# A vision-transformer tower on one core: gate and up projections share one block, six tiles of the down projection move on, and the last stage starts inside the layers' draining steps

## The chip, the cores and the metric

The kernel runs on one core of one Trainium2 chip. The metric is the device time of one execution in microseconds (us); less is better. Within the core five engines run their own instruction streams and wait for each other through semaphores: PE (matrix products and transposes; "PEld" is its loading of weights), DVE (elementwise and reductions), ACT (activation functions, copies, conversions), POOL (small elementwise work and reductions over partitions) and SP (which issues DMA transfers).

## The reference, cut to what matters

64 images of 64 tokens, 256 features, f32; the rows are held as 32 tiles of 128 tokens.

```
h = patches @ W + b
h = h + attention(layernorm(h))
x = act_qdq(layernorm(h))                   # one scale for the whole array
gate = act_qdq(x @ w_gate.T); up = act_qdq(x @ w_up.T)
sig  = fixed_qdq_u16(sigmoid(gate))
gate = act_qdq(gate * sig)                  # its scale needs max|gate*sig| over everything
h = h + act_qdq(gate * up) @ w_down.T       # and this one max|gate*up|
x = layernorm(h)
x = x + global_latent_attn(rmsnorm(x)); x = x + local_gqa_attn(rmsnorm(x)); h = h + x
x2, p2 = |h|^2, |prototypes|^2
w = softmax(-sqrt(max(x2 + p2 - 2 h @ prototypes.T, 0)) / t);  top 2 of 32, renormalised
out = h + sum over the two: w * (A[i] @ (B[i] @ layernorm(h)) + bias[i])
```

(The last two lines work on layernorm(h) throughout.) Every act_qdq divides by one scale that is the largest absolute value of a whole array over 32767, so no element of the next step can be rounded before the last element of this one is known. These are the places where the program has to stop and gather.

## The kernel before, in words

The program is a row of phases, each in a block of its own; at a block's end all engines meet at a barrier. In order: patch embedding with the first attention, `gate_phase`, `up_phase`, `mix_phase`, `down_phase`, `layer_phase` (both modes of the second attention), `experts_phase`. There is no planner: each engine's order is what the code writes out. `over` runs a step function for t = 0, 1, ...: a few steps written singly, then a hardware loop, then `depth` draining steps in which no new tile enters; a stage that works on tile t - lag asks `has(lag)`.

The feed-forward part works on 48 chunks of 128 x 512 (8 groups of tokens x 6 slices of 768 features). In `gate_phase` PE makes a chunk (four products into one of six banks of PSUM), ACT copies it to SBUF, and DVE takes its absolute maximum (L1117). At the block's end the maxima become the scale. `up_phase` then does this for each chunk: PE makes the up chunk (L1224); ACT turns the gate chunk into whole numbers (L1243), copies the up chunk to a row buffer (L1248), which SP stores to DRAM (L1214), and takes the sigmoid (L1237); DVE takes the up chunk's maximum (L1272), rounds the sigmoid (L1278), multiplies gate by sigmoid (L1282), and takes the absolute maximum of the product (L1287). `mix_phase` reads the up rows back in 24 pieces of 128 x 1024, three buffers deep (L1334); ACT makes whole numbers of both factors (L1352, L1353), DVE multiplies and takes the maximum (L1379, L1384). `down_phase` takes 32 tiles: DVE scales and rounds (L1465), ACT takes the rounding constant off again (L1433), PE makes six products (L1444), DVE adds the result to `h_all` (L1470). While it runs, SP loads the layers' tables.

`layer_phase` first sets up: constants on POOL and DVE, norm weights multiplied into the projections, two of its matrices fused on PE; SP loads the experts' tables meanwhile. Then a pipeline of 64 steps (32 tiles in each mode) with 8 draining steps, t = 64 to 71, and 8 banks of PSUM (sc has four; hy, xq, pj, ao one each). `experts_phase` has its own set-up (prototype norms), then 32 steps with 8 draining: DVE takes a tile's statistics (L1753), POOL makes the scale, ACT normalises, PE turns the tile and compares it with the prototypes, DVE picks the best two, PE turns the shares (L1599) and applies the first maps (L1606), widens the shares (L1615) and applies the second maps (L1625), and SP stores the tile. A tile passes `turn_x` and `compare` in step n + 2, `turn_shares` and `first_maps` in step n + 5, the second maps in step n + 6.

## Time and profile before

| what | value |
|---|---|
| median of 3 runs | 1273.58 us (1273.23 to 1275.64) |
| the profiled execution's own time | 1271.99 us |
| its span (first to last instruction) | 1270.2 us |
| busy over the span | PE 87%, DVE 78%, ACT 54%, POOL 26% |

The blocks begin and end at: gate 351.7 to 452.2, up 452.5 to 560.2, mix 560.5 to 622.0, down 622.2 to 712.2, layers 712.5 to 1092.8, experts 1093.1 to the end. In rows of the timeline the first number is the start, the second the duration; successive instructions of one engine overlap by about 0.1 us, so the step from one start to the next, not the duration, is what an instruction costs a busy engine. Square brackets give the idle time of the engine before the instruction and what ended it. In rows of windows each engine's busy us stands with its number of instructions; PEclk is the granted TensorE clock as a share of the full one, so 0.50 is 1.2 GHz and 1.00 is 2.4 GHz.

### The profile page before, as it was taken

Reading aid. Unit: us, or ns where it says so; the run is one execution under the profiler, and the core shown is the slowest. Engines: PE = TensorE matmul, PEld = TensorE weight load, DVE = VectorE, ACT = ScalarE, POOL = GpSimd, SP = SyncE. Lnnn points to the kernel's source line nnn. Section 1 sums busy time; section 2 is a strip of 40 time slices with the busy share of each in tenths; the row PEclk is TensorE's granted clock in tenths of the full one; section 3 lists DMA queues with packets and bytes.
Section 4 is the critical chain, followed back from the end, with each engine's and each line's share of the span. In section 5 each row is a group of like instructions: output and inputs, shape, how many; then the busy total and the mean of one; then the engine's idle time right before and its main releaser. Section 6 shows DMA issues by size and latency. Waiting matters only on the chain. (4 is left out here: it accounts for less than half of the span.)

```text
span 1270.2 us, 29086 instructions
## 1 busy us (share of the span) xinstructions
PE 1101.2 (87%) x8044; PEld 775.1 (61%) x8044; DVE 988.9 (78%) x3120; ACT 690.8 (54%) x1717; POOL 329.7 (26%) x1024
## 2 busy tenths in 40 slices
PE   6999999999879999910399589999999999699998
PEld 4788878887734443300288445555555555599997
DVE  3899999998524479989733489999999998677774
ACT  1344344434334378869433177787877778444442
POOL 0124434433000000000000144444444443344340
PEclk9999999999789999965599799999999999799999
DMA  5111111110000023348300100000000000000000
GB/s 198 41 49 38 37 44 42 37 37 13 1 0 1 0 83 125 124 151 254 119 1 0 40 2 1 0 0 0 2 2 0 0 0 1 2 26 25 25 29 30
DMA packets 23720, 50.17 MB, mean 40 GB/s; under 512 B 3536, under 2 KB 8688, under 8 KB 23664
## 3 DMA queue, kind: packets, MB, share of 16 engines
q1 hardware_dynamic: 23664, 49.51, 11.6%
q8 instruction: 25, 0.41, 0.1%
q14 instruction: 31, 0.25, 0.1%
HBM read 32.72 MB, written 16.78 MB: 39 GB/s over the span
## 5 line engine op out<-in xcount | busy, mean ns | idle before, releaser
L1444 PE MATMUL down_out<-ffn_down,down_whole 128*128 128x256 f32 x384 | 86.3, 387 | 79.7 <-ACT down_whole L1433 79.7
L1444 PEld LDWEIGHTS down_out<-ffn_down,down_whole 128*128 128x128 f32 x384 | 73.9, 194 | 92.5 <-ACT down_whole L1433 80.6
L322 PE MATMUL patch_hy<-patch_w_patch,patch_patches 128*128 128x256 f32 x384 | 99.1, 412 | 8.1 <-DMA identity<-in_identity 7.4
L759 PE MATMUL layer_pj<-ffn_gate,layer_xT 128*128 128x384 f32 x256 | 101.1, 518 | 4.4 <-ACT layer_xT L829 4.4
L1224 PE MATMUL up_prod<-x_all,ffn_up 128*128 (+1 forms) x192 | 89.6, 607 | 5.3 <-PEq L1079 1.7
L451 ACT ACTIVATE patch_probs<-patch_probs 128x512 f32<-128x512 f32 x64 | 40.4, 630 | 95.1 <-DVE patch_probs L577 95.1
L322 PEld LDWEIGHTS patch_hy<-patch_w_patch,patch_patches 128*128 128x128 f32 x384 | 76.1, 205 | 24.2 <-DMA identity<-in_identity 7.4
L1148 PE MATMUL gate_prod<-x_all,ffn_gate 128*128 (+1 forms) x192 | 84.0, 594 | 0.0
L1117 DVE TENSOR_REDUCE gate_peaks<-gate (+1 forms) x48 | 32.9, 686 | 55.7 <-ACT gate L1171 55.7
L1224 PEld LDWEIGHTS up_prod<-x_all,ffn_up 128*128 128x128 f32 x192 | 34.2, 189 | 60.6 <-issue 38.6
L835 ACT ACTIVATE layer_probs<-layer_sc 128x512 f32<-128x512 f32 x128 | 69.5, 595 | 2.4 <-PE layer_sc L781 0.8
L426 ACT COPY patch_v_diag<-patch_v_rows 64x32 f32<-64x32 f32 x128 | 27.9, 218 | 70.1 <-PE patch_ao L361 62.5
L361 PEld LDWEIGHTS patch_ao<-patch_v_diag,patch_probsT 128*128 128x128 f32 x512 | 64.0, 197 | 2.6 <-ACT patch_probsT L446 0.6
L1625 PE MATMUL experts_yb<-experts_a_maps,experts_lowT 128*128 128x256 f32 x256 | 63.8, 392 | 0.0
L1606 PE MATMUL experts_first<-experts_xT,experts_b_maps 128*128 128x128 f32 x512 | 63.4, 278 | 0.0
L1433 ACT ACTIVATE down_whole<-down_magic 128x768 f32<-128x768 f32 x32 | 26.9, 843 | 66.5 <-DVE down_magic L1465 66.5
L1148 PEld LDWEIGHTS gate_prod<-x_all,ffn_gate 128*128 128x128 f32 x192 | 36.2, 192 | 42.8 <-issue 42.8
L759 PEld LDWEIGHTS layer_pj<-ffn_gate,layer_xT 128*128 128x128 f32 x256 | 43.8, 191 | 30.1 <-ACT layer_xT L829 5.5
L361 PE MATMUL patch_ao<-patch_v_diag,patch_probsT 128*128 128x34 f32 x512 | 61.6, 277 | 0.3 <-ACT patch_probsT L446 0.3
L1606 PEld LDWEIGHTS experts_first<-experts_xT,experts_b_maps 128*128 128x128 f32 x512 | 60.9, 195 | 0.2
L937 POOL TENSOR_TENSOR layer_sumsq<-layer_sumsq,layer_half_eps 128x20 f32<-128x20 f32 x64 | 18.4, 288 | 160.7 <-ACT layer_guess L872 160.7
L1470 DVE SCALAR_TENSOR_TENSOR h_all<-down_out,scales,h_all 128x256 f32 (+1 forms) x32 | 15.5, 484 | 54.2 <-PE down_out L1444 54.2
(239 smaller groups left out, 2989.3 us busy)
## 6 DMA issues: line engine op xcount, KB each, us to landing
patch_patches<-in_patches SPq DMA_DIRECT2D x32, 384.0 KB, 3.0
up_rows_dram<-up_up_rows SPq DMA_DIRECT2D x48, 256.0 KB, 2.0
x_all<-up_rows_dram SPq DMA_DIRECT2D x24, 512.0 KB, 4.5
out<-experts_result SPq DMA_DIRECT2D x32, 128.0 KB, 1.7
patch_w_patch<-in_w_patch SPq DMA_DIRECT2D x1, 768.0 KB, 4.6
patch_ffn_raw<-in_ffn_gate SPq DMA_DIRECT2D x1, 768.0 KB, 7.5
patch_ffn_raw<-in_ffn_up SPq DMA_DIRECT2D x1, 768.0 KB, 8.8
patch_ffn_raw<-in_ffn_down SPq DMA_DIRECT2D x1, 768.0 KB, 10.2
```

The source lines that it names most:

```text
L322: mm = pe.matmul(hy[:, 0:D], patches[:, s, c], w_patch[:, c], start=c == 0, stop=c == PC - 1)
L361: mm = pe.matmul(ao[:, at:at + 2 * (HD + 1)], probsT[:, s, t, img * P:(img + 1) * P], v_diag[:, s, img, t % 2].rearrange("p g d -> p (g d) ...
L426: nc.scalar.copy(v_diag[par * SEQ:(par + 1) * SEQ, s, img, :, par, 0:HD], v_rows[img * SEQ:(img + 1) * SEQ, s, par * 32:par * 32 + 32].rea ...
L451: nc.scalar.activation(part, part, ACT.Exp, scale=scale).then_inc(exp_done, 1)
L759: mm = pe.matmul(pj[:, 0:QKV], xT[:, s, c], w_qkv[late][:, c], start=c == 0, stop=c == KC - 1)
L835: nc.scalar.activation(probs[:, s, 2 * rl:2 * rl + 2], sc[:, 2 * rl:2 * rl + 2, 0:2 * P], ACT.Exp, scale=scale).then_inc(exp_done, 1)
L1117: nc.vector.tensor_reduce(keep["gate_peaks"][:, oc, bass.ds(g, 1)], gate[:, oc, bass.ds(g * GROUP, GROUP)], AX.X, ALU.max, apply_absolute_ ...
L1148: mm = pe.matmul(prod[:, oc], w_gate[:, c, oc * P:(oc + 1) * P], x_all[:, bass.ds(g * TPG, TPG), c * P:(c + 1) * P], start=c == 0, stop=c ...
L1224: mm = pe.matmul(prod[:, oc], w_up[:, c, oc * P:(oc + 1) * P], x_all[:, bass.ds(g * TPG, TPG), c * P:(c + 1) * P], start=c == 0, stop=c == ...
L1444: mm = pe.matmul(out[:, s, 0:D], whole[:, s, c], w_down[:, c], start=c == 0, stop=c == FC - 1)
L1606: mm = pe.matmul(first[:, cols], b_maps[:, c, cols], xT[:, r, c], start=c == 0, stop=c == KC - 1)
L1625: mm = pe.matmul(yb[:, 0:D], lowT[:, s, c * P:(c + 1) * P], a_maps[:, c], start=False, stop=c == LOW // P - 1)
```

## The change: what it does

- **One block for gate and up** (`gate_up_phase`, L1458 of the changed kernel). The gate chunk's peak is taken as a maximum and a minimum (L1630, L1631) in place of one absolute maximum. PE goes from the last gate chunk straight to the first up chunk, without a barrier. The up part is written out in full, 48 chunks. Multiplying and taking the maximum are one DVE instruction, `tensor_tensor_reduce` (L1682), on the negated product; since gate times sigmoid is largest in size either at the largest gate value or among the negative ones, the positive side comes from one number, the largest gate value (`silu_top`). Every sixth gate chunk is made whole by DVE (L1671) and not by ACT. There are four row buffers for the stores, and SP reads the first piece of each of mix's six slices back during groups 2 to 7.
- **mix** finds these six pieces loaded and has six row buffers; its chain of scales has one step more.
- **down** does 26 of the 32 tiles' products (`NOW`), in loops of two and not of four. The other six are only rounded and converted (`LATE_TILES`), after the last `add`. Their products and sums stand in the layers' steps 0 to 5 (`late_product`, L1137; `late_sum`, L1352). The layers' set-up (`prepare`, POOL's constants, the fused matrices) is done inside down, and ACT loads the layers' function table at its end.
- **The experts run in the layers' block.** Their steps 0 to 5 stand behind the layers' draining steps t = 66 to 71 (`FIRST`), engine by engine, on the banks that the layers leave (pj, xq, ao, sc, hy); the set-up on DVE stands in the layers' step 34; SP loads the experts' tables once the layers' first output is made.

```diff
-def over(eng, step, counts, depth, peel, unroll=2, ring=2):
+def over(eng, step, counts, depth, peel, unroll=2, ring=2, begin=0, tail=None):
...
+        if tail:
+            tail(t)
...
+        FIRST = total + 2
+        def beyond(eng, step, ring):
+            def tail(t):
+                n = t - FIRST
+                if n >= 0:
+                    step(n, n // 2, n % ring, lambda lag: lag <= n, lambda lag: False)
+            def rest():
+                over(eng, step, (TILES,), BEYOND, BEYOND_PEEL, 4, ring, total + DEPTH - FIRST)
+            return tail, rest
...
+            sp.wait_ge(y_done, 1)
             load(sp, ahead)
             sp.wait_ge(ahead["sem"], ahead["loads"])
...
+            def late_product(n):
+                bank = (ao, hy)[n % 2]
+                wait_for(pe, late_added, n - 1)
+                for c in range(FC):
+                    mm = pe.matmul(bank[:, 0:D], late_whole[:, n, c], w_ffn_down[:, c], start=c == 0, stop=c == FC - 1)
+                mm.then_inc(late_done, 1)
...
+                if isinstance(t, int) and t < LATE_TILES:
+                    late_product(t)
...
+            tail, rest = beyond(pe, tensor_of(pe), 4)
+            over(pe, step, counts, DEPTH, PEEL, 4, 2, 0, tail)
+            rest()
...
+                    sp.wait_ge(prod_done, CHUNKS + FC * (q + 1))
+                    sp.dma_start(back[:, q], keep["up_dram"][:, first, 0:2 * GROUP]).then_inc(loaded[q], 16)
+            for q in range(4):
+                sp.wait_ge(stored[q], 16 * CHUNKS // 4)
         @block.gpsimd
...
+            def up_group(g):
+                for oc in range(FC):
+                    if isinstance(g, int) and g == 0:
+                        pe.wait_ge(gate_kept, FC * (NG - 1) + oc + 1)
+                    wait_for(pe, up_peaked, after(g, FC * (g - 1) + oc + 1))
+                    product(g, oc, w_up)
...
+            def keep_up(m):
+                oc = m % FC
+                wait_for(act, prod_done, CHUNKS + m + 1)
+                wait_for(act, stored[m % 4], 16 * (m // 4))
+                nc.scalar.copy(up_rows[:, m % 4], prod[:, oc]).then_inc(up_kept, 1)
...
+            def sigmoid(m):
+                if m % FC or not m:
+                    wait_for(act, gate_ready, m + 1 - (m - 1) // FC if m else 1)
+                else:
+                    wait_for(act, own_gate_ready, m // FC)
+                wait_for(act, sig_whole, m - 1)
...
-            def step(g, i, s, has, late):
-                for oc in range(FC):
-                    if has(0):
-                        up_peak(g, oc)
-                    behind(whole_sigmoid, g, oc, 1, has)
-                    behind(gated_peak, g, oc, 2, has)
-                    behind(multiply, g, oc, 1, has)
...
+            def peaks(g, oc):
+                wait_for(dve, gate_kept, FC * g + oc + 1)
+                chunk = gate[:, oc, bass.ds(g * GROUP, GROUP)]
+                nc.vector.tensor_reduce(keep["gate_peaks"][:, oc, bass.ds(g, 1)], chunk, AX.X, ALU.max)
+                nc.vector.tensor_reduce(gate_lows[:, oc, bass.ds(g, 1)], chunk, AX.X, ALU.min).then_inc(peaked, 1)
...
+            def whole_gate(m):
+                g, oc = divmod(m, FC)
+                wait_for(dve, gated, m - 3)
+                nc.vector.tensor_scalar(gate_int[:, m % 4], gate[:, oc, g * GROUP:(g + 1) * GROUP], sc[:, 3:4], None, ALU.mult).then_inc(own_gate_ready, 1)
+            def whole_sigmoid(m):
+                wait_for(dve, sig_ready, m + 1)
+                wait_for(dve, gated, m - 2)
+                nc.vector.tensor_scalar(sig_int[:, m % 3], sig[:, m % 2], 65536.0, 65535.0, ALU.mult, ALU.min).then_inc(sig_whole, 1)
+            def minus_product(m):
+                g, oc = divmod(m, FC)
+                wait_for(dve, sig_whole, m + 1)
+                nc.vector.tensor_tensor_reduce(gate[:, oc, g * GROUP:(g + 1) * GROUP], gate_int[:, m % 4], sig_int[:, m % 3], -1.0, 0.0,
+                                               ALU.mult, ALU.max, keep["silu_peaks"][:, oc, g:g + 1]).then_inc(gated, 1)
+            for m in range(CHUNKS + 2):
+                if m < CHUNKS:
+                    up_peak(m)
+                if m + 1 < CHUNKS and (m + 1) % FC == 0:
+                    whole_gate(m + 1)
+                if 1 <= m <= CHUNKS:
+                    whole_sigmoid(m - 1)
...
+            for u in range(1, UNITS):
                 for oc in range(FC):
-                    wait_for(sp, up_ready, FC * u + oc - 2)
-                    sp.dma_start(up_rows[:, oc % 3], keep["up_dram"][:, oc, bass.ds(u * UNIT, UNIT)]).then_inc(loaded[oc % 3], 16)
...
+    NOW = TILES - LATE_TILES
...
+            for n in range(LATE_TILES):
+                act.wait_ge(rounded, NOW + n + 1)
+                nc.scalar.activation(late_whole[:, n].rearrange("p c t -> p (c t)"), magic[:, n % 2].rearrange("p c t -> p (c t)"),
+                                     ACT.Copy, bias=-MAGIC).then_inc(whole_ready, 1)
+            nc.scalar.preload_act_table_set("natural_log_exp_and_others")
...
+            def prepare(k):
+                if k == 1:
+                    nc.vector.memset(kz[:], 0.0)
+                    nc.vector.memset(v_diag[:], 0.0)
+                    nc.vector.memset(ones[:], 0.0).then_inc(set_up, 1)
...
                 if has(1):
                     add(t - 1, 1 - s)
-            over(dve, step, (TILES,), 1, 4, 4)
+                if isinstance(t, int) and 1 <= t <= 3:
+                    prepare(t)
+            over(dve, step, (NOW,), 1, 4)
+            for n in range(NOW, TILES):
+                round_out(n, n % 2)
+            dve.wait_ge(fused, 1)
+            for c in range(KC):
+                nc.vector.tensor_scalar(w_qkv[0][:, c, D:QKV], kv[:, c * P:(c + 1) * P], w_norm[0][:, c:c + 1], None, ALU.mult)
```

On DVE, the up part, two successive chunks before (`up_prod` is the bank of PSUM, `gate` the array in SBUF that holds first gate and then its product with the sigmoid):

```order
L1272 TENSOR_REDUCE up_peaks<-up_prod 128x1 [waits up_kept]
L1278 TENSOR_SCALAR up_sig_int<-up_sig 128x512 [waits up_sig_ready]
L1287 TENSOR_REDUCE silu_peaks<-gate 128x1 [waits up_gated]
L1282 TENSOR_TENSOR gate<-up_gate_int,up_sig_int 128x512 [waits up_sig_whole]
L1272 TENSOR_REDUCE up_peaks<-up_prod 128x1 [waits up_kept]
```

The same place now (`wide_` is the merged block):

```order
L1665 TENSOR_REDUCE up_peaks<-wide_prod 128x1 [waits wide_up_kept]
L1676 TENSOR_SCALAR wide_sig_int<-wide_sig 128x512 [waits wide_sig_ready]
L1682 ISA gate,silu_peaks<-wide_gate_int,wide_sig_int 128x512 [waits wide_sig_whole]
L1682 ISA silu_peaks 128x1
L1665 TENSOR_REDUCE up_peaks<-wide_prod 128x1 [waits wide_up_kept]
```

Four instructions over 512 columns for each chunk became three, and a short one that writes the 128 maxima; and the multiplication of a chunk now comes one turn later than the rounding of its sigmoid, where before it stood in the same turn.

On DVE, the end of down and the start of the layers' block, now:

```order
L1900 SCALAR_TENSOR_TENSOR h_all<-down_out,scales,h_all 128x256 [waits down_down_done]
L1895 TENSOR_SCALAR x_all<-gate,scales 128x768 [waits down_whole_ready] x6
L1939 TENSOR_SCALAR ffn_gate<-down_kv,layer_w_norm_global 128x128 [waits down_fused]
L1939 TENSOR_SCALAR ffn_gate<-down_kv,layer_w_norm_global 128x128
L1805 UNCONDITIONAL_BRANCH
L1347 UNCONDITIONAL_BRANCH [waits barrier_Pool_Activation_PE_DVE_SP_release]
```

Before, the last of 32 adds stood directly ahead of the barrier; six roundings now stand between.

On PE, the draining steps t = 68 to 71 of the layers, now (`layer_hy<-layer_w_out_local` is a layer tile's output product, `experts_` are the experts' operands in the layers' banks):

```order
L742 MATMUL layer_pj<-identity,experts_xn 128x128 [waits experts_consts_ready,experts_xn_ready]
L742 MATMUL layer_pj<-identity,experts_xn 128x128
L750 MATMUL layer_xq<-experts_protos,experts_xT 128x32 [waits layer_qkt_ready,experts_xt_ready]
...
L1187 MATMUL layer_ao<-layer_probs,layer_v_diag 32x128 [waits layer_at_ready,layer_v_ready,layer_exp_done]
...
L1198 MATMUL layer_hy<-layer_w_out_local,layer_aT 128x256 [waits layer_out_steps,layer_at_ready]
...
L742 MATMUL layer_pj<-identity,experts_xn 128x128 [waits experts_xt_ready,experts_xn_ready]
...
L757 MATMUL layer_pj<-identity,experts_shares 128x128 [waits experts_xt_ready,experts_share]
L765 MATMUL layer_ao<-experts_xT,experts_b_maps 128x128 [waits layer_at_ready]
```

Before, all rows of L742 to L765 (there L1585 to L1606) stood behind the layers' last output product and a barrier; now the first tile's turn and comparison stand ahead of the last layer tiles' mixing, so PE waits for the experts' `xn` and `xT` in front of layer work.

## Rows read from the trace of the kernel before

**Rows 1.** Windows, the up block and the experts' block.
```profile
452.50:560.20 107.70, 89.56 (x192) 34.23 (x192) 103.53 (x197) 88.29 (x145) 0.35 (x1) 0.94 0.30 117
1093.10:1270.20 177.10, 168.09 (x1316) 151.74 (x1316) 123.91 (x712) 71.99 (x224) 63.33 (x192) 0.96 0.07 24
```

**Rows 2.** Timeline, up block, one chunk's turn on DVE and ACT.
```profile
540.84 0.71 DVE L1272 TENSOR_REDUCE up_peaks<-up_prod 128x512 f32 x1
541.07 0.72 ACT L1243 ACTIVATE up_gate_int<-gate,scales 128x512 int16 x1 [0.31 <-DVE gate L1282]
541.44 0.44 DVE L1278 TENSOR_SCALAR up_sig_int<-up_sig 128x512 uint16<-128x512 f32 x1
541.70 0.56 ACT L1248 COPY up_up_rows<-up_prod 128x512 f32<-128x512 f32 x1
541.78 0.70 DVE L1287 TENSOR_REDUCE silu_peaks<-gate  x1
542.17 0.72 ACT L1237 ACTIVATE up_sig<-up_gate_int,scales 128x512 f32<-128x512 int16 x1
542.37 0.70 DVE L1282 TENSOR_TENSOR gate<-up_gate_int,up_sig_int 128x512 int16 x1
...
542.97 0.71 DVE L1272 TENSOR_REDUCE up_peaks<-up_prod 128x512 f32 x1
```

**Rows 3.** Timeline, from the last gate chunk to the first up chunks.
```profile
450.89 0.59 ACT L1171 COPY gate<-gate_prod 128x512 f32<-128x512 f32 x1 [1.13 <-PE gate_prod L1148]
...
452.51 10.97 PE L1224 MATMUL up_prod<-x_all,ffn_up 128*128 128x512 f32 x25 [1.66 <-PEq L1079]
...
454.04 0.72 ACT L1243 ACTIVATE up_gate_int<-gate,scales 128x512 int16<-128x512 f32 x1 [2.56 <-DVE scales L1267]
...
456.83 1.28 ACT L1237 ACT_TABLE_LOAD   x1
```

**Rows 4.** Timeline, the last up chunk's peak, and mix's first conversion.
```profile
555.73 0.71 DVE L1272 TENSOR_REDUCE up_peaks<-up_prod 128x512 f32 x1
...
562.24 0.15 DVE L1373 TENSOR_TENSOR scales<-mix_top,scales 128x1 f32<-128x1 f32 x1
564.34 1.15 ACT L1352 ACTIVATE mix_up_int<-x_all,scales 128x1024 int16<-128x1024 f32 x1 [8.07 <-DMA x_all<-up_rows_dram]
```

**Rows 5.** Timeline, down: the first product, the first and the last add.
```profile
625.45 10.75 PE L1444 MATMUL down_out<-ffn_down,down_whole 128*128 128x256 f32 x39 [79.73 <-ACT down_whole L1433]
...
630.41 0.48 DVE L1470 SCALAR_TENSOR_TENSOR h_all<-down_out,scales,h_all 128x256 f32<-128x256 f32 x1 [5.36 <-PE down_out L1444]
630.82 0.61 DVE L1465 TENSOR_SCALAR down_magic<-gate,scales 128x768 f32<-128x768 f32 x1
631.46 0.84 ACT L1433 ACTIVATE down_whole<-down_magic 128x768 f32<-128x768 f32 x1 [5.33 <-DVE down_magic L1465]
...
711.74 0.48 DVE L1470 SCALAR_TENSOR_TENSOR h_all<-down_out,scales,h_all 128x256 f32<-128x256 f32 x1 [2.00 <-PE down_out L1444]
```

**Rows 6.** Timeline, POOL's first instruction in the gate block and its first product in the layers.
```profile
357.39 0.38 POOL L1098 PARTITION_ALL_REDUCE gate_top<-gate_top  x1 [9.94 <-issue]
...
721.54 0.19 POOL L915 TENSOR_TENSOR layer_small<-layer_mean_var,layer_pair_factor 128x2 f32<-128x2 f32 x1 [8.67 <-issue]
```

**Rows 7.** Windows, the layers' first steps, their draining, and the experts' first steps.
```profile
726.00:746.00 20.00, 14.04 (x103) 7.44 (x102) 16.42 (x62) 10.27 (x31) 9.82 (x35) 0.93 0.00 1
1078.00:1093.00 15.00, 9.88 (x133) 6.23 (x132) 9.56 (x25) 7.16 (x21) 0.00 (x0) 1.00 0.00 1
1093.00:1108.00 15.00, 9.18 (x39) 7.36 (x40) 10.03 (x75) 6.87 (x20) 8.71 (x29) 0.54 0.01 2
```

**Rows 8.** Timeline, the experts' first statistics and first maps of tiles 0 and 1.
```profile
1094.75 0.42 DVE L1753 BATCH_NORM_STATS2 experts_stats<-h_all 128x6 f32<-128x256 f32 x1
...
1105.43 2.96 PE L1606 MATMUL experts_first<-experts_xT,experts_b_maps 128*128 128x128 f32 x16
...
1109.71 1.95 PE L1606 MATMUL experts_first<-experts_xT,experts_b_maps 128*128 128x128 f32 x16
```

More of the change, by code:

```diff
@@ L65, in over @@
     for kind, count in enumerate(counts):
[L66 removed]
+        for t in range(max(done, begin), done + peel):
             single(t)
@@ L1065, in step @@
                     rope(t - 2, s, (r + 2) % 4, late(2))
+                if isinstance(t, int) and t < LATE_TILES:
+                    late_sum(t)
                 if has(6):
                     divide(t - 6, s)
-            over(dve, step, counts, DEPTH, PEEL, 4, 4)
+            over(dve, step, counts, DEPTH, PEEL, 4, 4, 0, tail)
+            rest()
 GROUP = 512
@@ L1155, in step @@
                 if has(1):
-                    product(t - 1)
+                    gate_group(t - 1)
             over(pe, step, (NG,), 1, 2)
+            over(pe, lambda t, i, s, has, late: up_group(t), (NG,), 0, 2)
         @block.scalar
@@ L1445, in step @@
                 mm.then_inc(down_done, 1)
-            over(pe, step, (TILES,), 0, 4, 4)
+                if isinstance(n, int) and n == 3:
+                    pe.wait_ge(ahead["sem"], ahead["loads"])
+                    for c in range(KC):
+                        mm = pe.matmul(kv[:, c * P:(c + 1) * P], w_kv_down[:, c * P:(c + 1) * P], w_kv_up[:, :], start=True, stop=True)
+                    mm.then_inc(fused, 1)
+            over(pe, step, (NOW,), 0, 4)
         @block.vector
```

1047 lines of the change are left out of this document (523 added, 524 removed).

## The prediction, on record before the change was run

> **What bounds the kernel now.** I read the windows of the blocks first, then the timeline inside each block that the change touches, because the blocks have different limits and the shares of the whole span hide that. In the up block DVE is busy 103.5 of 107.7 us and PE only 89.6; in the experts' block PE is busy 168.1 of 177.1 [rows 1]. One chunk's turn in the up block shows that nothing waits on DVE: the four instructions start at 540.84, 541.44, 541.78 and 542.37 and the next turn at 542.97, so they cost 0.60 + 0.34 + 0.59 + 0.60 = 2.13 us, and 48 of these are the block. ACT needs 2.13 less the 0.31 that it waits, 1.82, of which 0.10 overlaps when it is pressed: 1.72 [rows 2]. PE needs one chunk's time: ACT's copy of a gate chunk takes 0.59 and waits 1.13 for PE, together 1.72 [rows 3]. So PE and ACT both stand at 1.72 behind a DVE at 2.13. Down is PE's: 31 tiles from 630.41 to 711.74 are 2.62 us each [rows 5]. Between the blocks an engine's pipeline empties and fills, and there PE falls to half clock.
>
> **The up part.** Per chunk DVE loses the reduction of 0.59 us and gets the second row of the fused instruction, and a sixth of a conversion. That conversion is priced as the sigmoid's rounding, 0.34, so 0.06 per chunk; ACT loses a sixth of its 0.63 and comes to 1.62 [rows 2]. The trace has no DVE instruction that multiplies and reduces in one. From below it costs the multiplication alone, 0.60; from above the two that it replaces, 1.19. It reads two int16 operands over 512 columns as the multiplication does, which is the nearest row, so I take 0.60, and 0.15 for its second row, which writes 128 values. DVE: 0.60 + 0.34 + 0.06 + 0.75 = 1.75 us, just above PE. A turn now starts at about 458.0: ACT's last gate copy ends at 451.5 [rows 3], the two reductions take 1.2 us, the chain of scales was 1.5 us long (452.51 to 454.04, [rows 3]) and gets two steps of about 0.2, ACT's table load of 1.28 now stands ahead of the first chunk, with two one-column instructions at 0.25, and ACT converts and copies for 1.1. PE meanwhile fills six banks without the 1.66 us of barrier [rows 3] and is never late. The last chunk's peak comes at 458.0 + 47 x 1.75 = 540.3 and not at 555.73 [rows 4]; the rest of the block, 4.5 us before (555.7 to 560.2), loses two reductions, so it ends at 543.5. **Gain 16.7 us.** Bounds: if DVE gets under PE, PE's 48 chunks from 450.9 end at 533.5 and the block about 538, a gain of 22; if the fused instruction costs 1.19 and its second row 0.06, a turn is 2.19 and the block ends 4 us later than now. The 48 added minimum reductions hide under PE, which is busy all through the gate part, and cost 0.6 us after the last chunk, counted above. SP's six loads back sit between stores; the transfer share was 0.30 in this block [rows 1], so they find room.
>
> The Trainium skill has a rule that speaks against this: "Vector Engine (DVE) Microarchitecture Reference", section "7. Points that are easy to get wrong", says that its instruction form of two SBUF sources with an accumulator runs at half throughput when the sources aren't bf16. Here the sources are int16, in SBUF. The row shows the plain multiplication at 0.60 us a chunk [rows 2], and no run here shows the form with an accumulator. By that rule the instruction would take twice 0.60, the turn 2.26, and nothing would be gained; by the row, 16.7.
>
> **mix.** The first conversion starts at 564.34 because a load ends then; the scales are ready at 562.4 [rows 4]. With the piece loaded it starts when the scales do, one step of 0.2 us later. **Gain 1.75.** Its loop stays DVE's.
>
> **down.** Six tiles fewer are 6 x 2.62 = 15.7 us less PE. Against it: the six roundings now stand behind the last add, and ACT converts each (0.84, overlapping: about 0.75); with the rounding ahead of the first, the add and the table load of 1.28 that is 0.4 + 0.6 + 6 x 0.75 + 1.28 + 0.5 for the fused weights and the barrier = 7.3, where 0.8 stood (711.74 to 712.5) [rows 5]. So 6.5 lost. The set-up in steps 1 to 3 is 1.5 and 0.9 us of DVE ahead of a rounding that has 0.6 us to spare (ACT's conversion ends at 632.3, the second tile's product begins near 633.0, [rows 5]): 1.4 lost; the fused matrices on PE 0.7; shorter loops 0.5. It comes to 15.7 - 9.1. **Gain 6.5**, between 4 and 9.
>
> **The layers' start.** The set-up of 4 us is gone from it, but POOL decided before: its first product came 8.67 us after its memsets, while the statistics that it uses were long there, and "issue" means that it waited for nothing in the profile. In the gate block its first instruction came 5.65 us after the block's start at 351.7 [rows 6]. POOL's kind of instruction changes at both places, and at the same places after the change. So the first product comes 5.7 to 8.7 us after the block begins, and before it was 9.0: a gain of 0.3 to 3.4. PE makes the first two late tiles in that time (at half clock, since it has been idle: the first tile in down took 4.96, 625.45 to 630.41, [rows 5]). The other four cost 10.5 us of PE in steps where it is idle 6.0 of 20 us [rows 7], so about 3.5 stays. **Gain 0**, within 3. In "GPSIMD Engine Reference", section "2.1 Instruction dispatch", the Trainium skill puts the first call of a newly loaded kernel at about 6 us with no instruction in the profile; by that price POOL would start at the earlier of the two times, and the sum would be about 1 us lower.
>
> **The junction.** In the last 15 us of the layers DVE is idle 5.4 and PE 5.1; in the 15 after it DVE has 10.0 us of work and PE runs at 0.54 of its clock [rows 7]. The set-up takes 1.6 (1093.1 to the first statistics at 1094.75), then the first tile needs 10.7 us through five engines to its first maps at 1105.43, which take 2.96 at half clock where the second tile's take 1.95 [rows 8]. After the change DVE's 10.0, less the set-up of 1.6 that moves to step 34, less the 5.4 of idle time that it fills, leave it busy until 1095.8; a tail of 1.7 for shares, turn and copy, then first maps of 2.4, between the two clocks: the first tile's end at 1099.9 and not 1108.4. **Gain 8.5.** Bounds: nothing overlaps but barrier and set-up, 2; all but the last step does, 12. After the second tile PE is the limit at one step as now, so the lead is kept to the end. The set-up's 1.6 in step 34 falls on DVE, where it takes at most as much off the gain.
>
> **Sum.** 16.7 + 1.75 + 6.5 + 0 + 8.5 = 33.5. The span of 1270.2 becomes 1236.7, the run 1271.99 becomes 1238.5; the median is 1.6 above the profiled run, so 1240.
>
> **Rivals.**
> - Fusing gains nothing, because the instruction costs like the two it replaces (or twice the multiplication): the up part gives back 21 to 24 us, 1262. For it: two operands and a reduced result in one pass is more than any DVE row here does. Against: reductions and multiplications each run at 0.60 for 512 columns [rows 2].
> - The junction gives only its lower bound: PE and ACT run in order, and the experts' first turn and comparison stand ahead of the last layer tiles' mixing, so that each drained step waits for a chain through POOL. 1246.5. For it: DVE is already busy 9.6 of 15 us there [rows 7].
> - DVE gets under PE: 1235.
> - Other side: the fused instruction is so slow that it eats all. The price is 33.5 / 48 = 0.70 us per chunk more than 0.75, so from 1.45 us on the kernel is slower; at 1.8 it is 1257 + 33 = 1290. For it: it is the one operation with no row at all. Against: that is more than a multiplication, a reduction and the short row one after another, 1.34.
>
> **How the numbers follow.** Forecast with the parts' own bounds, 1233 to 1246: 0.58; DVE under PE, 0.10; the junction at its lower bound, 0.14; fused at the cost of two, 0.13; slower, 0.03; no change to measure (0.2%, about 2.5 us, which is what a measurement here can tell), 0.02. The range of 1229 to 1257 leaves out the cases with a fused instruction at the cost of two and beyond, and little else. Faster 0.95, same 0.02, slower 0.03.
>
> **What would show it.** DVE's step in the up part: 1.75 or less, against 2.2; PE without idle time from the last gate chunk on, for at least six up chunks. mix's first conversion right behind the scales. In down 26 adds 2.62 apart and some 7 us from the last to the next block. POOL's first product 6 to 9 us after that. The first tile's first maps near 1099 less what was gained earlier, that is some 6 us after the layers' last residual add. It would be wrong if DVE's step is over 1.9, if ACT with its sigmoid becomes the limit of the up part, or if the layers' draining steps grow by as much as the experts' start moves ahead.

## The result and the profile after

The changed kernel takes 1238.07 us (median of 4 runs, 1235.98 to 1239.6), beside 1273.4 before: ratio 0.9722, 95% interval 0.9697 to 0.9748. The forecast was 1240. The profiled execution has a span of 1237.6 us for 1270.2, so 32.6 us have to be found. The stretches below run from one event of the timeline to the next, the same events in both kernels.

| stretch | before | after | change | forecast |
|---|---|---|---|---|
| start to ACT's last gate copy | 450.89 | 450.41 | -0.5 | 0 |
| to mix's first reduction (up part) | 109.64 | 89.21 | -20.4 | -16.7 |
| to mix's first conversion | 3.81 | 2.07 | -1.7 | -1.75 |
| to down's first reduction (mix) | 57.90 | 57.90 | 0 | 0 |
| to the layers' block (down) | 90.3 | 82.8 | -7.4 | -6.5 |
| to the layers' first output (L1046, now L1419) | 41.2 | 46.2 | +5.0 | 0 |
| to the add of t = 66 | 321.6 | 320.6 | -1.0 | 0 |
| to the end of tile 1's first maps (junction) | 36.35 | 29.85 | -6.5 | -8.5 |
| to the end | 158.5 | 158.5 | 0 | 0 |

Reductions here are those on DVE; a stretch ends where the event of its row starts, the junction with the end of the maps. Up to ACT's last gate copy the kernels of most runs below are the same, and it still falls anywhere between 447.3 and 451.2 in their traces, so the 0.5 us of the first row are no effect.

The sum came within 2 us of the measured time by luck, because errors cancel: the up part gave 3.7 us more than forecast, down 0.9, and two stretches forecast as unchanged 1.5; the layers' start took 5 us that were forecast as nothing, and the junction gave 2.0 less.

**The up part.** Timeline of the changed kernel, one turn; these rows answer to [rows 2].

```profile
502.82 0.72 ACT L1593 ACTIVATE wide_gate_int<-gate,scales 128x512 int16<-128x512 f32 x1
502.96 0.43 DVE L1676 TENSOR_SCALAR wide_sig_int<-wide_sig 128x512 uint16<-128x512 f32 x1
503.30 0.68 DVE L1682 CUSTOM_DVE_ANT_0 gate<-wide_gate_int,wide_sig_int 128x512 f32<-128x512 int16 x1
503.43 0.58 ACT L1588 COPY wide_magic_x<-wide_prod 128x512 f32<-128x512 f32 x1
503.90 0.73 ACT L1602 ACTIVATE wide_sig<-wide_gate_int,scales 128x512 f32<-128x512 int16 x1
503.91 0.08 DVE L1682 DVE_READ_ACCUMULATOR2_ANT silu_peaks<- 128x1 f32 x1
504.04 0.69 DVE L1665 TENSOR_REDUCE up_peaks<-wide_prod 128x1 f32<-128x512 f32 x1
504.52 0.72 ACT L1593 ACTIVATE wide_gate_int<-gate,scales 128x512 int16<-128x512 f32 x1
```

The fused instruction starts at 503.30, its second row at 503.91 and the next instruction at 504.04: 0.61 and 0.13 us, where the multiplication alone was 0.60. The 0.13 is not what the second row costs: the reduction at 504.04 takes the chunk that ACT's copy had only just finished (503.43 and 0.58 us). Where the copy is ready in time, the second row and the reduction start together, and DVE's turn is 1.55 us:

```profile
507.69 0.69 DVE L1665 TENSOR_REDUCE up_peaks<-wide_prod 128x1 f32<-128x512 f32 x1
...
509.24 0.08 DVE L1682 DVE_READ_ACCUMULATOR2_ANT silu_peaks<- 128x1 f32 x1
509.24 0.68 DVE L1665 TENSOR_REDUCE up_peaks<-wide_prod 128x1 f32<-128x512 f32 x1
```

ACT goes from conversion to conversion in 1.70 us without a gap; in every sixth turn, where DVE converts, ACT needs 1.09 and DVE 1.95. Six turns on DVE are about 1.95, 1.55, 1.55, 1.66, 1.70 and 1.70 us, so ACT paces about half of them and DVE the others. From the first up peak at 457.39 to the 48th the mean turn is 1.67 us:

```profile
450.21 82.56 PE L1532 MATMUL wide_prod<-x_all,ffn_up 128*128 128x512 f32 x192
...
457.39 0.69 DVE L1665 TENSOR_REDUCE up_peaks<-wide_prod 128x1 f32<-128x512 f32 x1 [3.05 <-ACT wide_magic_x L1588]
...
536.08 0.69 DVE L1665 TENSOR_REDUCE up_peaks<-wide_prod 128x1 f32<-128x512 f32 x1
...
541.69 1.15 ACT L1745 ACTIVATE mix_up_int<-x_all,scales 128x1024 int16<-128x1024 f32 x1 [4.42 <-DVE scales L1768]
```

PE starts the up chunks with no wait (450.21), where [rows 3] showed 1.66 us, and makes all 48 without one, 1.72 us each. That is more than DVE's mean turn: the peaks trail PE's chunks by 5.5 us at the start and by 3.3 at the end. So PE is now the slowest of the three engines, by 0.05 us a chunk. mix's first conversion now waits for the scales and not for a load [rows 4].

**Down's end and the layers' start.** Timeline of the changed kernel; its last row is the layers' first output, and the row in a fence of its own is the same of the kernel before.

```profile
675.14 0.48 DVE L1900 SCALAR_TENSOR_TENSOR h_all<-down_out,scales,h_all 128x256 f32<-128x256 f32 x1 [2.00 <-PE down_out L1868]
...
676.18 4.64 ACT L1858 ACTIVATE x_all<-x_all 128x768 f32<-128x768 f32 x6 [4.24 <-DVE x_all L1895]
...
680.84 1.28 ACT L1860 ACT_TABLE_LOAD   x1
682.38 1.28 ACT L1223 ACT_TABLE_LOAD   x1 [0.26 <-PEq L1805]
682.42 5.16 PE L1137 MATMUL layer_ao<-ffn_down,x_all 128*128 128x256 f32 x12 [7.32 <-PEq L1805]
...
690.07 0.18 POOL L1305 TENSOR_TENSOR layer_small<-layer_mean_var,layer_pair_factor 128x2 f32<-128x2 f32 x1 [89.51 <-issue]
...
692.24 0.44 PE L1144 MATMUL layer_xq<-identity,layer_xn 128*128 128x128 f32 x2 [2.07 <-DVE x_all L1372]
...
728.61 0.41 DVE L1419 TENSOR_TENSOR x_all<-x_all,layer_hy 128x256 f32 x1
```

```profile
753.68 0.41 DVE L1046 TENSOR_TENSOR x_all<-x_all,layer_hy 128x256 f32 x1
```

The tail is 7.28 us from the last add to the next block (forecast 7.3). Its table load on ACT, the last work ahead of the barrier, buys nothing: the layers' own program loads the same table again at 682.38, when ACT has no other work until 692.71. No run leaves the first load out. POOL's first product comes 7.65 us after the block's start, and the first late product on PE takes about 5 us at half clock, both inside the forecast's bounds [rows 5, 6]. But from POOL's first product to the first output it is 38.5 us now and was 32.1 (721.54 to 753.68): with the late products in them these steps are 6.4 us longer. The run e3 shows below that 1.7 of the 6.4 belong to PE's clock in this execution.

**The junction.** Windows of the changed kernel over the layers' last steps (columns as in [rows 7]), and PE's rows in them.

```profile
1061.00:1065.00 4.00, 2.49 (x32) 1.88 (x33) 3.67 (x19) 1.88 (x6) 2.15 (x6) 1.00 0.00 0
1065.00:1069.00 4.00, 1.82 (x11) 1.37 (x10) 3.54 (x22) 1.56 (x5) 2.11 (x7) 1.00 0.00 0
1069.00:1073.00 4.00, 3.54 (x18) 3.10 (x17) 2.82 (x20) 2.48 (x8) 1.58 (x7) 0.55 0.03 6
1073.00:1077.00 4.00, 4.00 (x26) 3.81 (x25) 2.80 (x20) 1.30 (x5) 1.67 (x5) 0.59 0.00 0
```

```profile
1068.35 1.10 PE L1198 MATMUL layer_hy<-layer_w_out_local,layer_aT 128*128 128x256 f32 x4 [1.72 <-DVE x_all L1419]
...
1071.79 3.62 PE L765 MATMUL layer_ao<-experts_xT,experts_b_maps 128*128 128x128 f32 x16
...
1077.15 1.95 PE L765 MATMUL layer_ao<-experts_xT,experts_b_maps 128*128 128x128 f32 x16
```

DVE is the full engine in the first two windows (3.5 to 3.7 of 4 us), PE waits for it, and after 1.82 busy us of 4 PE is granted half clock (0.55, 0.59) just before the first maps come: 3.62 us, where tile 1's take 1.95. The first maps start at 1071.79, ahead of the layers' last residual add (1072.91): that add now comes 23.7 us after the add of t = 66, where it came after 17.1, since the experts' first work stands in front of it.

### The profile page after: what moved, and what is told of

The parts are those of the page before. It is cut to its first block and busy times, and to the rows that moved or that the text cites. A ratio compares the mean times of both kernels' runs of the same rounds, so it can differ in the third digit from the quotient of the medians.

```text
span 1237.6 us, 28760 instructions
## 1 busy us (share of the span) xinstructions
PE 1091.7 (88%) x8044; PEld 777.2 (63%) x8044; DVE 996.4 (81%) x3180; ACT 682.5 (55%) x1713; POOL 327.6 (26%) x1025
## 5 line engine op out<-in xcount | busy, mean ns | idle before, releaser
L1868 PE MATMUL down_out<-ffn_down,x_all 128*128 128x256 f32 x312 | 71.1, 391 | 70.6 <-ACT x_all L1852 70.6
L1868 PEld LDWEIGHTS down_out<-ffn_down,x_all 128*128 128x128 f32 x312 | 60.2, 196 | 81.7 <-ACT x_all L1852 71.9
L1532 PE MATMUL wide_prod<-x_all,ffn_gate 128*128 (+1 forms) x192 | 83.9, 594 | 0.0
L1532 PE MATMUL wide_prod<-x_all,ffn_up 128*128 (+1 forms) x192 | 82.6, 592 | 0.0
L1532 PEld LDWEIGHTS wide_prod<-x_all,ffn_up 128*128 128x128 f32 x192 | 36.5, 190 | 45.9 <-issue 44.5
L765 PE MATMUL layer_ao<-experts_xT,experts_b_maps 128*128 128x128 f32 x512 | 64.1, 280 | 0.0
L786 PE MATMUL layer_hy<-experts_a_maps,experts_lowT 128*128 128x256 f32 x256 | 63.8, 392 | 0.0
L1532 PEld LDWEIGHTS wide_prod<-x_all,ffn_gate 128*128 128x128 f32 x192 | 36.2, 192 | 42.7 <-issue 42.7
L765 PEld LDWEIGHTS layer_ao<-experts_xT,experts_b_maps 128*128 128x128 f32 x512 | 61.4, 196 | 0.2
L1247 ACT COPY layer_v_diag<-layer_v_rows 64x32 f32<-64x32 f32 x256 | 54.7, 214 | 4.6
L1630 DVE TENSOR_REDUCE gate_peaks<-gate (+1 forms) x48 | 32.9, 685 | 28.3 <-ACT gate L1569 28.3
```

Of the source, the lines that this page charges most:

```text
L765: mm = pe.matmul(first[:, cols], b_maps[:, c, cols], xT[:, r, c], start=c == 0, stop=c == KC - 1)
L786: mm = pe.matmul(yb[:, 0:D], lowT[:, s, c * P:(c + 1) * P], a_maps[:, c], start=False, stop=c == LOW // P - 1)
L1247: nc.scalar.copy(v_diag[par * SEQ:(par + 1) * SEQ, s, img, :, par * HD:(par + 1) * HD], v_rows[img * SEQ:(img + 1) * SEQ, r, par * 32:par ...
L1532: mm = pe.matmul(prod[:, oc], w[:, c, oc * P:(oc + 1) * P], x_all[:, bass.ds(g * TPG, TPG), c * P:(c + 1) * P], start=c == 0, stop=c == KC ...
L1630: nc.vector.tensor_reduce(keep["gate_peaks"][:, oc, bass.ds(g, 1)], chunk, AX.X, ALU.max)
L1868: mm = pe.matmul(out[:, s, 0:D], whole[:, s, c], w_down[:, c], start=c == 0, stop=c == FC - 1)
```

## The experiments

Each starts from the changed kernel. "To mix" is from the scale's reduction on POOL to mix's first conversion (88.7 us in the changed kernel); "junction" is from the add of t = 66 to the end of tile 0's first maps (26.2; before the change 33.1). "The add" of a layer's step is the residual add into `h_all`. In brackets behind a time stand its ratio to the kernel before and the 95% interval. The changed kernel's interval is 0.9697 to 0.9748; those of e3 to e8 and of e10 overlap it, and e2 is a single run. For these the times alone decide little, and the readings rest on the stretches of the traces. e1, e9 and e11 lie clear of it.

**e1: the fused instruction taken apart.**

```diff
-                nc.vector.tensor_tensor_reduce(gate[:, oc, g * GROUP:(g + 1) * GROUP], gate_int[:, m % 4], sig_int[:, m % 3], -1.0, 0.0,
-                                               ALU.mult, ALU.max, keep["silu_peaks"][:, oc, g:g + 1]).then_inc(gated, 1)
+                nc.vector.scalar_tensor_tensor(gate[:, oc, g * GROUP:(g + 1) * GROUP], gate_int[:, m % 4], -1.0, sig_int[:, m % 3],
+                                               ALU.mult, ALU.mult).then_inc(gated, 1)
+                nc.vector.tensor_reduce(keep["silu_peaks"][:, oc, g:g + 1], gate[:, oc, g * GROUP:(g + 1) * GROUP], AX.X, ALU.max)
```

> The changed kernel with the fused instruction taken apart again: a negated multiplication (scalar_tensor_tensor) and a maximum, everything else of the merged block kept. My theory, that the up part gained because one instruction costs DVE little more than the multiplication: DVE's turn becomes 0.60 + 0.34 + 0.06 + 0.59 + 0.60 = 2.19 us where it is now 1.67 on the mean, so mix's first conversion comes 47 x 0.52 = 24 us later, near 566, and the kernel takes about 1262. Rival, that the gain came from putting the blocks together (no barrier, PE never idle, ACT relieved of a sixth of its conversions): under 5 us are lost, 1243 or less.

Measured: 1261.43 us (ratio to before 0.990, 0.9882 to 0.9918). Its timeline, from one up peak to the next:

```profile
522.59 0.70 DVE L1665 TENSOR_REDUCE up_peaks<-wide_prod 128x1 f32<-128x512 f32 x1
523.19 0.43 DVE L1676 TENSOR_SCALAR wide_sig_int<-wide_sig 128x512 uint16<-128x512 f32 x1
523.52 0.69 DVE L1688 TENSOR_REDUCE silu_peaks<-gate 128x1 f32<-128x512 f32 x1
524.12 0.70 DVE L1682 SCALAR_TENSOR_TENSOR gate<-wide_gate_int,wide_sig_int 128x512 f32<-128x512 int16 x1
524.72 0.70 DVE L1665 TENSOR_REDUCE up_peaks<-wide_prod 128x1 f32<-128x512 f32 x1
...
565.62 1.15 ACT L1752 ACTIVATE mix_up_int<-x_all,scales 128x1024 int16<-128x1024 f32 x1 [7.75 <-DVE scales L1775]
```

A turn is 2.13 us, as before the change, and to mix is 113.6 us, 24.9 more than fused and even 2.1 more than the 111.5 of the kernel before. All of the up part's gain hangs on the fused instruction. Joined as here, with seven gate conversions moved to DVE (0.40 us each, from 506.35 to 506.75 in the changed kernel), the blocks gain nothing without it, since DVE was the limit; joining them without these conversions was not run.

**e2: all conversions on ACT** (`whole_gate` on DVE dropped, ACT's for every chunk).

> All 48 gate conversions on ACT again, the fused instruction kept. Theory: ACT needs 1.72 us for a chunk where DVE now needs 1.63, so the turn goes from 1.67 on the mean to 1.72 and mix starts 2 to 3 us later, near 544. Rival, that DVE sets the turn alone: mix starts 3 us earlier, near 539.

Measured, one run: 1241.09; to mix 89.6 us, 0.8 later, and the mean turn 1.69 (79.5 us for 47). The direction is the theory's and the size a third of it: moving one conversion in six buys under 1 us. With all conversions on it ACT paces every turn at 1.70, and PE makes its 48 chunks without a wait in the same 82.56 us, so neither engine could gain much more. The junction is 2.4 us longer in this execution, for the reason that the last section names, so the run's time as a whole says little.

**e3 and e4: when the experts begin** (`FIRST = total + 8`, and `total + 4`, for `total + 2`).

> The experts' step 0 after the last draining step (FIRST = total + 8), still in one block, with the set-up in step 34. Theory, that the overlap is worth what the trace of the changed kernel shows: the layers' last residual add comes 6.6 us earlier, near 1066, since nothing of the experts stands ahead of it; the first tile's first maps end about 14 us after it (16.0 before, less barrier and set-up), near 1080, where they ended at 1075.4; so 4 to 5 us slower, about 1242.5. Rival, that in-order waiting eats the whole overlap and only the missing barrier and set-up count: within 1 us of 1238.

> The experts' steps 0 to 3 behind the draining steps 68 to 71 (FIRST = total + 4). Theory, that every step that is overlapped gains about the same: two steps less overlap, 1.5 to 2.5 us slower than the change, about 1240. Rival, that the experts' first turns stand in the way of the layers' last tiles, and that starting later loses less than it frees: 0 to 2 us faster, 1236 to 1238.

Measured: e3 1240.58 (0.9747, 0.9731 to 0.9764), e4 1242.42 (0.9764, 0.9742 to 0.9785). The chain fits the first theory: in e3 the layers' last add of tile 31 starts at 1061.08, 17.1 us after the add of t = 66, as before the change, where the changed kernel takes 23.7; and the junction is 31.5 us, 5.3 longer.

```profile
1061.08 0.42 DVE L1422 TENSOR_TENSOR h_all<-h_all,x_all 128x256 f32<-128x256 f32 x1
...
1071.90 3.62 PE L765 MATMUL layer_ao<-experts_xT,experts_b_maps 128*128 128x128 f32 x16
```

So the overlap of six steps is worth 5.3 us of the junction's 6.9 (33.1 to 26.2), and barrier and set-up the other 1.6; by the medians e3 loses only 2.5. In its profiled execution the layers' first output comes 2.2 us sooner after the block's start: POOL's first product 0.5 sooner, and the way from PE's first transposition to the first output 34.7 us for 36.4. That is PE's clock and not the edit. The same steps in the changed kernel, then in e3, and e3's rows at both ends of that way:

```profile
694.00:697.00 3.00, 3.00 (x8) 2.04 (x7) 2.66 (x10) 0.19 (x1) 1.21 (x4) 0.50 0.00 0
```

```profile
691.00:694.00 3.00, 2.94 (x15) 2.34 (x13) 2.51 (x11) 0.49 (x2) 1.08 (x3) 1.00 0.00 0
```

```profile
688.67 0.44 PE L1144 MATMUL layer_xq<-identity,layer_xn 128*128 128x128 f32 x2 [1.57 <-DVE x_all L1372]
...
723.35 0.41 DVE L1419 TENSOR_TENSOR x_all<-x_all,layer_hy 128x256 f32 x1
```

e6, e9 and e11 are also granted the full clock from the first transposition to the first output, and take 34.4 to 34.6 us for it; e1, e2, e4, e8 and e10 have a stretch at half clock in it, and take 36.1 to 36.4.

e4 is slower than forecast: its junction is 29.0, 2.9 longer, and the stretch behind it 1.9 longer, with tile 1's maps at half clock too (3.07 us). Two steps less of overlap cost 4.7 us in the trace, more than the 2.5 that were expected as the most. Starting later does free the layers' tiles (their last add comes 21.0 us after that of t = 66 for 23.7), but it loses more than it frees, so the rival is refuted.

**e5: two late tiles** (`LATE_TILES = 2`).

> Two late tiles and not six. Theory: the two that hide behind POOL's first wait stay hidden; the other four cost 2.6 us each in down (10.5), but take 4 x 0.75 = 3.0 off the tail after down's last add and 6.4 off the layers' first steps, where the trace of the changed kernel shows 6.4 us more from POOL's first product to the first output: 1.1 us slower, about 1239. Rival, my prediction's step, that PE's idle time takes 6 of the 10.5 us: the layers give back only 3.5, so 4 us slower, 1242. Second rival, that the late products are free there: 7.5 slower, 1245.5.

Measured: 1241.54 (0.9744, 0.9724 to 0.9764), 3.5 slower. Down is 7.3 longer to the first statistics (90.17 for 82.86), as all three theories have it (7.5), and the first output comes 4.45 earlier (41.7 us after the statistics for 46.2). The rival's number for the layers, 3.5, is a slip: PE's idle 6.0 us taken from the 10.5 leave 4.5, and that is what was measured; the theory's 6.4 is not reached. But the clock differs between the two traces. The windows of e5 at the layers' start:

```profile
700.00:705.00 5.00, 2.26 (x7) 1.14 (x8) 3.47 (x13) 0.98 (x4) 2.14 (x6) 1.00 0.00 0
705.00:710.00 5.00, 3.15 (x7) 1.60 (x7) 3.34 (x12) 1.43 (x5) 2.18 (x8) 0.52 0.00 0
```

Without the four products PE is idle more than half of 700 to 705 and then granted half clock; the changed kernel, whose block starts 8.1 us earlier, is granted 0.96 to 1.00 from 697 to 707, and half clock in the 3 us ahead of that. So the late products pay for a part of themselves, and the 4.45 us are what they cost net of the clock. The junction of e5 is 2.6 us longer in its profiled execution (28.8), for the reason that the last section names.

**e6: POOL's first product of the layers' kind in down.**

```diff
-            nc.gpsimd.memset(constants["rms_eps_act"][:], RMS_EPS)
+            nc.gpsimd.memset(constants["rms_eps_act"][:], RMS_EPS).then_inc(pool_set, 1)
+            pool.wait_ge(pool_set, 1)
+            nc.gpsimd.tensor_tensor(early[:], constants["rms_eps_act"][:], constants["rms_eps_act"][:], ALU.mult)
```

> One more POOL product of one column in down, right after its constants, so that what POOL does before its first product in the layers is done while PE works in down. Theory, that POOL's 7.7 us there are a one-time cost at the change from the reduction over partitions to products, and that PE's first two late products (to 690.2) hide all but the last of it: the first transposition starts near 690.2 and not at 692.2, 2 us faster, about 1236. Rival A, that it belongs to the block's start and can't be moved: no change. Rival B, that POOL alone sets the layers' start: 6 to 7 us faster, 1231.

Measured: 1235.98 (0.9719, 0.9701 to 0.9738), 2.1 less by the medians.

```profile
607.16 0.18 POOL L1848 TENSOR_TENSOR down_early<-layer_rms_eps_act 128x1 f32<-128x1 f32 x1 [9.09 <-issue]
...
680.70 0.19 POOL L1305 TENSOR_TENSOR layer_small<-layer_mean_var,layer_pair_factor 128x2 f32<-128x2 f32 x1 [73.36 <-DVE layer_mean_var L1362]
...
687.72 0.38 PE L1144 MATMUL layer_xq<-identity,layer_xn 128*128 128x128 f32 x2
```

The wait moved: 9.09 us now stand in down, and in the layers the first product comes 0.7 us after the block's start (679.98). The first transposition comes 7.7 us after it, for 9.8, as the theory has it: PE's two late products (to 687.7) were the next limit.

**e7: the late tiles rounded in down's own steps.**

```diff
+                if isinstance(t, int) and 4 <= t < 4 + LATE_TILES:
+                    late = NOW + t - 4
+                    nc.vector.tensor_scalar(late_whole[:, t - 4], gate[:, :, late * TILE:(late + 1) * TILE], sc[:, 9:10], MAGIC,
+                                            ALU.mult, ALU.add).then_inc(late_rounded, 1)
...
-            for n in range(NOW, TILES):
-                round_out(n, n % 2)
```

> The six late tiles are rounded and converted in down's steps 4 to 9, one beside each regular tile, in place in their own buffer, and not after the last add. Theory, that the 7.3 us between the last add and the next block are the six roundings and conversions and nothing else: they fall to about 1.5 (add, fused weights, barrier) since DVE and ACT are idle over half of every step; 5.5 us faster, about 1232.5, and POOL's first product still comes 7.7 us after the block's start. Rival: the added roundings hold up the regular ones in the same steps, PE waits, and the gain is under 2 us.

Measured: 1236.44 (0.9708, 0.9682 to 0.9734), 1.6 less by the medians.

```profile
675.81 0.48 DVE L1901 SCALAR_TENSOR_TENSOR h_all<-down_out,scales,h_all 128x256 f32<-128x256 f32 x1 [2.00 <-PE down_out L1869]
...
677.12 2.83 PE L1137 MATMUL layer_ao<-ffn_down,x_all 128*128 128x256 f32 x12 [1.35 <-PEq L1805]
...
684.38 0.19 POOL L1305 TENSOR_TENSOR layer_small<-layer_mean_var,layer_pair_factor 128x2 f32<-128x2 f32 x1 [84.70 <-issue]
```

The tail falls from 7.3 to 1.3 us, as expected, the table load with it (now at 672.61, ahead of the last adds); the 26 adds take 68.3 us for 66.8, so down is 4.4 shorter. And PE, not idle, makes the first late product in 2.83 and not 5.16 us. The run gained less than this, no more than the rival had, but for another reason: its POOL keeps PE waiting anyway (the first transposition comes 9.4 us after the block's start), and in the profiled execution the junction is 28.6 us, 2.5 longer, because PE's clock fell some 5 us earlier in it.

**e8: a reduction over partitions on POOL at the end of the patch block**, whose result nobody reads.

```diff
             over(pool, step, (TILES,), DEPTH, PEEL, 4)
+            nc.gpsimd.memset(early[:, 0:1], 0.0).then_inc(early_set, 1)
+            pool.wait_ge(early_set, 1)
+            nc.gpsimd.partition_all_reduce(early[:, 1:2], early[:, 0:1], P, MAX_ALL)
```

> A reduction over partitions of one column on POOL at the end of the patch block, whose result nobody reads, so that the same kind of change on POOL falls before the barrier. Theory: POOL's wait of 5.9 us at the gate block's start begins when its last product ends, 346.7, and not at 351.1: the first scale comes about 4 us earlier, 1234. Rival: the wait starts only with the next block, no change.

Measured: 1235.1 (0.9704, 0.9683 to 0.9725), 3.0 less by the medians.

```profile
353.82 0.38 POOL L530 PARTITION_ALL_REDUCE patch_early<-patch_early  x1 [5.71 <-issue]
...
354.83 0.35 POOL L1519 PARTITION_ALL_REDUCE wide_top<-wide_top  x1 [0.63 <-DVE wide_top L1619]
```

From the last peak of x on DVE (348.55) to the real reduction it is 6.3 us, and 9.8 in the changed kernel (347.17 to 357.00).

**e9: e6, e7 and e8 together; e10: products that nobody reads in the junction; e11: all of these.** The products stand in the experts' steps 3 and 4, on the layers' bank sc, which is free from t = 69 on:

```diff
+        def fill(t, counts):
+            if isinstance(t, int):
+                for _ in range(counts.get(t, 0)):
+                    pe.matmul(wide[:, 3, 2 * P:2 * P + D], identity[:, :], a_maps[:, 0], start=True, stop=True)
...
+            fill(t, {3: 1, 4: 1})
...
+            fill(t, {3: 4, 4: 3})
```

> The late tiles rounded in down's own steps, POOL's product in down and POOL's reduction at the end of the patch block, all three together. Theory, that the three lie one after another on the path: 3.5 us at the gate block's start, 4.4 in down (78.4 for 82.9), and at the layers' start PE, which has not been idle, makes its first two late products at full clock in 5.5 us with POOL ready before, so the first transposition comes 5.5 us after the block's start where it came 9.8: together 12 us less than the change, 1226. Rival, that they overlap in one cause (PE's clock or POOL's wait), so that the sum is no more than the two largest: 1230 or above.

> The changed kernel with nine products on PE that nobody reads, in the experts' steps 3 and 4 (layers' draining steps 69 and 70), on a bank that is free there. Theory, that the junction falls short because PE, idle in two of four us there, is granted half clock when the first maps come (0.55 in 1069 to 1073 after the layers' last comparison, 3.62 us for the first tile's maps where 1.95 is the full-clock time): with PE busier the clock stays at 1.00, the first tile's maps take about 2 us, and the experts start 2 to 3 us earlier, 1235.5. Rival, that the chain over DVE, ACT and POOL sets the junction: the clock stays up but the first maps start later by the products' 3.5 us, no gain or 1 us slower.

> The three moves of the run with all of them, and the nine products. By the theory on the clock 2 to 3 us under that run, 1223.5; by the rival the same as that run or 1 us more.

Measured: e9 1226.51 (0.9629, 0.9615 to 0.9644), e10 1236.74 (0.9711, 0.9696 to 0.9726), e11 1224.08 (0.9613, 0.9599 to 0.9626). In e9 the three come to 11.6 us less than the change, as the theory has it, and to more than the 6.7 of the three alone: e6 was held up by the late products at half clock, e7 by POOL, and here both limits are gone. The first transposition comes 5.2 us after the block's start, and PE is granted the full clock there. A row of e9, then windows and PE's rows of e10:

```profile
679.83 0.38 PE L1148 MATMUL layer_xq<-identity,layer_xn 128*128 128x128 f32 x2
```

```profile
1064.00:1068.00 4.00, 3.87 (x20) 3.11 (x20) 3.54 (x19) 1.56 (x5) 2.20 (x6) 1.00 0.01 4
1068.00:1072.00 4.00, 3.97 (x22) 3.01 (x21) 3.36 (x23) 1.56 (x5) 2.12 (x7) 1.00 0.00 0
1072.00:1076.00 4.00, 4.00 (x40) 3.84 (x39) 3.63 (x23) 2.52 (x9) 2.39 (x7) 1.00 0.01 2
```

```profile
1072.19 1.95 PE L765 MATMUL layer_ao<-experts_xT,experts_b_maps 128*128 128x128 f32 x16
...
1075.46 1.95 PE L765 MATMUL layer_ao<-experts_xT,experts_b_maps 128*128 128x128 f32 x16
```

The clock stays at 1.00 and the first maps take 1.95 us for 3.62, starting 0.5 us later after the add of t = 66. Tile 1's maps end 28.3 us after that add for 29.85. The run's 1.3 us are in the range of this 1.6 but not clear of noise beside the change; on e9, where the clock fell early, the products bring 2.4 by the medians (31.9 us to 29.7 in the traces; the two intervals overlap here too). In e11 the clock falls 15.1 us after the add of t = 66 and the first of the products comes only some 17 after it; with them it is back at 18.6, where in e9 it is at 28.3:

```profile
1050.00:1054.00 4.00, 3.83 (x13) 3.08 (x14) 2.35 (x11) 1.46 (x5) 2.05 (x5) 0.57 0.02 4
```

The theory on the clock holds, at two thirds of its size.

## Why the prediction was right

- **"I take 0.60, and 0.15 for its second row"**: the 0.60 is right, 0.61, and e1 shows that the whole of the up part hangs on it. The 0.15 is not there: where DVE is pressed, the second row adds nothing. The rule of the Trainium skill that was weighed there ("Vector Engine (DVE) Microarchitecture Reference", section "7. Points that are easy to get wrong") would have had 1.20. For two int16 operands and this instruction the trace does not bear it out; the trace calls the instruction CUSTOM_DVE_ANT_0, and no run shows whether it is of the form that the page means. The rival "fusing gains nothing" and the one on the other side fall with the 0.61.
- **"DVE: 0.60 + 0.34 + 0.06 + 0.75 = 1.75 us, just above PE"**: DVE alone needs 1.62 on the mean (five turns of 1.55, one of 1.95), and the turn is 1.67, under PE's 1.72. So the up part came out as in the rival "DVE gets under PE", which had a chance of 0.10, and its gain of 20.4 us is nearer that rival's 22 than the 16.7 of the sum. ACT, priced at 1.62 on the mean, needs 1.60, but 1.70 in five turns of six, and it paces about half of the turns: the sign "if ACT with its sigmoid becomes the limit of the up part" came true in part, and cost little because PE stands at 1.72. Two sums of this part are off: the terms of the first turn's start come to 457.5 and not 458.0 (measured 457.39), and the turn with a fused instruction of 1.19 leaves out its own second row (2.25, not 2.19).
- **mix**: right to 0.1 us.
- **down**: the tail of 7.3 right; set-up, fused matrices and loops cost 1.8 and not 2.6.
- **The layers' start, "The other four cost 10.5 us of PE in steps where it is idle 6.0 of 20 us, so about 3.5 stays. Gain 0"**: this is the step that failed, and first as a sum: 10.5 less 6.0 is 4.5. With POOL's 0.3 to 3.4 us its own terms make a loss of 1 to 4 us, where the sum has nothing. Measured: POOL gave 1.4, and the steps from its first product to the first output grew by 6.4, together a loss of 5.0. Of the 6.4, 1.7 are PE's half clock in this execution (e3); the other 4.7, and e5's 4.45, are near the 4.5. So the idle time did take some 6 of the 10.5 us. What was left out is the clock; since the kernel before and e5 have stretches at half clock of their own here, no run parts the two cleanly.
- **The junction, "then first maps of 2.4, between the two clocks"**: the overlap is real (e3: 5.3 us of the 6.9). The first maps began 22.5 us after the add of t = 66, which on the old time scale is 1097.9, as forecast within 0.4, but they ran wholly at half clock, 3.62, and delayed tile 1. e10 gives 1.6 of the missing 2.0 back. The sign "some 6 us after the layers' last residual add" did not come: the maps begin 1.1 us before that add, because the experts' work holds the layers' last tiles up by 6.6 us, which its sum does not contain.

## What to carry to other kernels

Read what a fused instruction costs from start to start, and look at what the next one waits for: here it cost what its multiplication cost alone, and its second row nothing. Then check which engine is next: here ACT at 1.70 and PE at 1.72 ended the gain 0.4 us per chunk further on, and joining two blocks without the fusing was worth nothing. Idle time of an engine that works in order takes in only a part of the work that is put there (here some 6 of 10.5 us), so the rest belongs into the sum, and the clock can add to it. And look at what an engine does first after a barrier: one-time waits (POOL's change of instruction, roundings left over) can be moved into a stage that another engine limits, and here three such moves and nine idle products took the kernel from 1238.1 to 1224.1 us.

## What the runs showed of the hardware

- POOL's wait when it changes between reductions over partitions and products follows the engine and not the block: 5.71 us in e8 directly behind its last work, 5.9 from the block's start in the changed kernel, toward reductions; toward products 6.7 to 7.7 in the layers without other loads, and 8.67 and 9.09 while tables were being loaded ([rows 6], e6). That the loads lengthen it is only argued from these numbers. The Trainium skill ("GPSIMD Engine Reference", section "2.1 Instruction dispatch") puts the first call of a newly loaded kernel at about 6 us, with no instruction in the profile. The 5.71 and 5.9 us agree with that, and the waits toward products are 0.7 to 3.1 us longer; that a loading is what POOL does there, no run shows.
- PE's clock in the junction falls at different moments in otherwise equal stretches: in the changed kernel, e1 and e8 20 us after the add of t = 66, in e6 17.6, in e2, e5, e7, e9 and e11 about 15. Falling at 15 lengthens the junction of e2, e5, e7 and e9 by 2.4 to 2.6 us. What decides between these is open. With nine more products on PE it did not fall in e10, and in e11, where it fell before they came, it was back some 10 us sooner than in e9.
